# Two constant operand patterns of a Mamba-2 and spline-FFN layer, made by GpSimd at another point of the prologue

### Which function is being tuned?

```python
xn = layernorm(x)                                  # x: (2, 2048, 256) f32
# branch 1: Mamba-2 with 32 heads of 16, state 128
gate, hBC, dt = split(xn @ in_proj_w.T)
xs, B, C = split(silu(causal_conv(hBC)))
dt = clip(softplus(dt + dt_bias), 0, 100);  Ad = -exp(A_log) * dt
A_cum = cumsum(Ad)                                 # within a chunk
L = exp(A_cum[i] - A_cum[j])  for i >= j           # per head: differences, then exp
Y = (C B^T * L) @ (xs * dt) + decayed carry-in state + D * xs
attn = rmsnorm(Y * silu(gate)) * norm_w @ out_proj_w.T
# branch 2: weights interpolated (Catmull-Rom) from control points
gate_w, up_w, down_w = spline(gate_cp), spline(up_cp), spline(down_cp)
ffn = (silu(xn @ gate_w.T) * (xn @ up_w.T)) @ down_w.T
out = x + attn + ffn
```

### What does the change do?

The two patterns are made in another place of POOL's program: `segr` right after the spline's basis, once DVE has made `win_l` (`in_low`), and `segl` once PE has read the basis for the last time (`spline_psum`); both stand ahead of POOL's first operation on `a_neg`. `segr` gets memory of its own (8 KB more per partition). `segl` lies where `basis` was, which now stands first among the temporaries. The tiles behind it shift. The instructions themselves stay the same; SP still waits for five counts of `pattern`.

```diff
+        segr = sb("segr", [P, NQ, 2, 4 * P], BF16)
+
         with ExitStack() as early:
+            basis = sb("basis", [P, WROW], c=early)
             raw_in = sb("raw_in", [P, KT, NIN], c=early)
             raw_out = sb("raw_out", [P, XB, HID], c=early)
-            basis = sb("basis", [P, WROW], c=early)
...
+        segl = sb("segl", [P, 4, 2, ST], BF16)
         lm = sb("lm", [P, XB, 4 * P])
...
-        segr = sb("segr", [P, NQ, 2, 4 * P], BF16)
-        segl = sb("segl", [P, 4, 2, ST], BF16)
...
                                  rep(seg_of[rows, :], width), ALU.mult).then_inc(sm["basis_ready"], 1)
+            pool.wait_ge(sm["basis_ready"], 2)
+            pool.wait_ge(sm["in_low"], 1)
+            w = 4 * REP
+            link(Gp.tensor_tensor(own[:, 0:w], ident[:, 0:w], ident[:, 32:32 + w], ALU.add))
...
+            one = bass.AP(ones, 0, [[P, P], [0, 2 * NQ], [0, 4], [0, P]])
+            Gp.tensor_tensor(segr[:].rearrange("p q f (j l) -> p (q f) j l", j=4),
+                             bass.AP(own, 0, [[w, P], [0, 2 * NQ], [1, 4], [0, P]]), one,
+                             ALU.mult).then_inc(sm["pattern"], 1)
+
+            pool.wait_ge(sm["spline_psum"], 3 * SPLINE_UNITS)
+            link(Gp.memset(segl[:].rearrange("p n f t -> p (n f t)"), 0.0))
+            for n in range(4):
+                rows = slice(32 * n, 32 * n + 5 * REP)
+                Gp.memset(segl[rows, n, :, :].rearrange("p f t -> p (f t)"), -1.0).then_inc(sm["pattern"], 1)
+                pool.wait_ge(sm["pattern"], n + 2)
             pool.wait_ge(sm["set_act"], 1)
...
                     pool.wait_ge(sm["w_trans"], len(W_GROUPS))
                     Gp.memset(xpad[:].rearrange("p a b c -> p (a b c)"), 0.0).then_inc(sm["pad_zero"], 1)
-
-                    pool.wait_ge(sm["in_low"], 1)
-                    pool.wait_ge(sm["out_w"], XB)
-                    pool.wait_ge(sm["ld_const"], 16 * N_CONST)
-                    st.did(Gp.memset(segl[:].rearrange("p n f t -> p (n f t)"), 0.0))
...
-                    Gp.tensor_tensor(segr[:].rearrange("p q f (j l) -> p (q f) j l", j=4),
-                                     bass.AP(own, 0, [[w, P], [0, 2 * NQ], [1, 4], [0, P]]), one,
-                                     ALU.mult).then_inc(sm["pattern"], 1)
```

More of the change, by code:

```diff
@@ L1263, in _ @@
                                  rep(seg_of[rows, :], width), ALU.mult).then_inc(sm["basis_ready"], 1)
+            pool.wait_ge(sm["basis_ready"], 2)
+            pool.wait_ge(sm["in_low"], 1)
+            w = 4 * REP
+            link(Gp.tensor_tensor(own[:, 0:w], ident[:, 0:w], ident[:, 32:32 + w], ALU.add))
+            link(Gp.tensor_tensor(own[:, 0:w], own[:, 0:w], ident[:, 64:64 + w], ALU.add))
+            link(Gp.tensor_tensor(own[:, 0:w], own[:, 0:w], ident[:, 96:96 + w], ALU.add))
+            link(Gp.tensor_tensor(own[:, 0:4], own[:, 0:4], own[:, 4:8], ALU.add))
+            link(Gp.tensor_tensor(own[:, 0:4], own[:, 0:4], own[:, 8:12], ALU.add))
+            one = bass.AP(ones, 0, [[P, P], [0, 2 * NQ], [0, 4], [0, P]])
[8 more added lines that the diff above has]
+                pool.wait_ge(sm["pattern"], n + 2)
             pool.wait_ge(sm["set_act"], 1)
```

### Where does the old version spend its time?

One profiled execution on the slowest core, in us unless ns is written; L12 is line 12 of the kernel. 1 busy time (PEld: TensorE's weight loads), 2 busy tenths in 40 slices (PEclk: granted clock), 3 DMA queues, 4 the chain that ended last, 5 costly groups with the idle time before them and its releaser, 6 DMA issues.

```text
span 894.3 us, 14489 instructions
## 1 busy us (share of the span) xinstructions
PE 789.4 (88%) x5300; PEld 549.2 (61%) x5369; DVE 610.1 (68%) x975; ACT 535.5 (60%) x1029; POOL 285.4 (32%) x329
## 2 busy tenths in 40 slices
PE   0989828999899998999899998999899998999675
PEld 0478715668566775668566775668566775668334
DVE  6267617687578857687678857786768757776665
ACT  0474227673777547763777557763877457763782
POOL 4021804421434124421434124322334034322342
PEclk9999959999999999999999999999999999999998
DMA  4343010020200310030200410030200310030100
GB/s 150 142 166 55 1 33 1 8 44 15 72 1 9 56 44 29 8 48 10 73 1 8 57 53 19 10 50 7 71 1 9 57 49 1 8 52 6 48 1 23
DMA packets 33526, 33.42 MB, mean 37 GB/s; under 512 B 11312, under 2 KB 28464, under 8 KB 33072
## 3 DMA queue, kind: packets, MB, share of 16 engines
q1 hardware_dynamic: 33456, 32.50, 15.7%
HBM read 23.81 MB, written 8.68 MB: 36 GB/s over the span
## 4 chain that ended last, share of the span: by engine, by line
PE 74%; DVE 8%; ACT 6%; issue 5%; POOL 3%; SPq 2%; another core or an unknown queue 1%; DMA 1%; DVEq 0%; ACTq 0%; POOLq 0%
PE ps L557 30%; PE ps L579 17%; PE ps L617 8%; PE ps L598 4%; PE ps L748 4%; PE ps L756 3%; PE ps L517 2%; ACT lm L912 2%; PE ps L625 1%; DVE acc L1085 1%; DVE y L1073 1%; ACT lm L914 1%; PE ps L570 1%; DVE xnt_l L1096 1%
## 5 line engine op out<-in xcount | busy, mean ns | idle before, releaser
L912 ACT ACTIVATE lm<-ps 128x512 f32<-128x512 f32 x256 | 151.7, 592 | 143.8 <-PE ps L598 82.6
L384 DVE TENSOR_TENSOR lm<-lm,gm 128x512 f32<-128x512 f32 x200 | 144.7, 727 | 100.3 <-ACT lm L914 100.3
L914 ACT ACTIVATE lm<-lm 128x512 f32<-128x512 f32 x256 | 161.6, 631 | 8.0
L617 PE MATMUL ps<-lm,xpad 128*32 128x128 f32 x2048 | 109.0, 288 | 26.9 <-DVE y L1073 17.4
L1085 DVE SCALAR_TENSOR_TENSOR acc<-pre,cw,acc 128x512 f32<-128x512 f32 x144 | 123.1, 855 | 9.5 <-ACT halo L867 9.4
L579 PE MATMUL ps<-wdn,inter 128*128 128x256 f32 x512 | 121.7, 380 | 0.4
L384 POOL TENSOR_TENSOR lm<-lm,gm 128x512 f32<-128x512 f32 x56 | 73.4, 1311 | 131.6 <-ACT lm L914 131.5
L826 ACT ACTIVATE th<-ps 128x512 f32<-128x512 f32 x96 | 57.0, 594 | 95.2 <-PE ps L557 94.2
L557 PE MATMUL ps<-xnt_h,wgu_h 128*128 128x512 f32 x256 | 111.7, 436 | 1.2 <-DVE wgu_l L1056 1.2
L617 PEld LDWEIGHTS ps<-lm,xpad 128*32 128x32 f32 x2048 | 42.2, 109 | 105.5 <-issue 75.2
L579 PEld LDWEIGHTS ps<-wdn,inter 128*128 128x128 f32 x512 | 96.8, 190 | 14.1 <-issue 1.4
(11 more groups left out here) (177 smaller groups left out, 1285.2 us busy)
## 6 DMA issues: line engine op xcount, KB each, us to landing
e_sb<-e_rows SPq DMA_DIRECT2D x64, 128.0 KB, 5.0
xin<-in_hidden_states SPq DMA_DIRECT2D x16, 256.0 KB, 3.9
res<-in_hidden_states SPq DMA_DIRECT2D x16, 256.0 KB, 3.1
out<-res SPq DMA_DIRECT2D x16, 256.0 KB, 2.3
spline_w<-wv SPq DMA_DIRECT2D x3, 1032.0 KB, 5.1
segl<-a_parts SPq DMA_DIRECT2D x96, 8.0 KB
segr<-a_parts SPq DMA_DIRECT2D x96, 8.0 KB
raw_in<-in_in_proj_w SPq DMA_DIRECT2D x1, 1376.0 KB, 7.7
```

What stands on the lines that cost most here:

```text
L384: return eng.tensor_tensor(slot, slot, gm[:, k // G, :].unsqueeze(1).broadcast_to([P, 4, P]), ALU.mult)
L617: last = nc.tensor.matmul(py[32 * j:32 * j + 32, (g // 2) * P:(g // 2 + 1) * P], xpad[:, q % 2, head(g, j), :], lm[:, k % 4, j * P:(j + 1) ...
L912: nc.scalar.activation(slot, pseg[k % 2][:], ACT.Relu).then_inc(sm["seg_read"], 1)
L914: nc.scalar.activation(slot, slot, ACT.Exp, scale=-1.0).then_inc(sm["l_ready"], 1)
```

### How fast was the old version?

| | |
|---|---|
| median of 3 runs | 900.76 us (896.26 to 902.39) |
| the profiled execution | 896.12 us, span 894.3 us |
| busy: PE, DVE, ACT, POOL | 88%, 68%, 60%, 32% |
| PE busy, by tenths, slices 1 to 8 of 40 (22.4 us each) | 0 9 8 9 8 2 8 9 |
| granted clock of PE in the same slices | 9 9 9 9 9 5 9 9 |
| chain of waits, first 145 us: POOL segr, SyncE L473, SyncE L470 | 4.8%, 4.8%, 3.8% |

### What did the forecast say?

The prediction took TensorE's wait for the two patterns, between first and second stage, as the bound where the change acts. It summed 17 + 1.5 - 2, or 16.5 us, from 900.76 to about 884 us, range 878 to 890.

### Faster or slower?

Faster: a run takes 1.4% less time than it did.

Over six executions each, the changed kernel takes a median of 884.38 us (883.65 to 889.32) and the kernel before 898.51 us (895.47 to 902.39): a ratio of 0.9859, 95% interval 0.9833 to 0.9885, that is 12.7 us less (10.3 to 15.0). The profiled execution took 889.32 us, span 887.5 us. Executions of either kernel fall at two levels some 5 us apart (the kernels differ by about 12 us at either level) and the two profiles come from different ones, so neither the medians (14.1 us apart) nor the spans (894.3 and 887.5) should simply be subtracted. The stages are compared instead.

What follows compares the result with a forecast made beforehand.

Steps and rivals of the forecast that it cites:

- The main cause: Between first and second stage: TensorE no longer waits for patterns and loads, starting near 111 us instead of 127.97, about 17 us gained.
- The gross gain: At the second stage's start: 17 us of wait plus 1.5 us from faster first matmuls and VectorE's normalisation, before costs.
- The half microsecond from VectorE: First stage's end: the normalisation, 3.60 us beside POOL's memset, moves out of TensorE's way for perhaps half a microsecond.
- The clock: Second stage's start: the granted clock had fallen during the wait, so the first matmuls should gain about 1 us more.
- the cost in the prologue: FFN weights: segr product holds L1044's addition, gate weights some 6 us later, up weights perhaps 1 us late; 2 us charged with segl memsets.
- The step that was wrong in kind: At 46 to 54 us: the segl memsets could hold VectorE's taps and splits for another microsecond.
- The rival: Prologue: three spline round trips stall, weights 20 us late, seg loads past 110 us: about 904 us; slower by over 1%: 0.01.

### Why was the prediction right, and where a term was off?

**The main cause.** The kernel takes 12.7 us less because TensorE no longer waits for the two patterns between the first and the second stage. Before, TensorE stood idle for 17.6 us there, until the last of 24 small loads had landed; those could not be issued until POOL had written the constant patterns (at 112.1 us), and SyncE needed 13.4 us to issue them. With the patterns made early that wait is gone: in the changed kernel SyncE issues the loads from 87.97 to about 102 us, and the stage starts at 116.96 us, right behind the tail that ends the first one. This is shown from both sides. The changed kernel with its loads held again until 115.83 us started the stage at 131.68 us and took 902.97 us, all of the gain and 4 us more; with only one of the two patterns (`segl`) made early, the loads were issued 6.95 us sooner, the stage began 6.9 us sooner, and the kernel took 7.0 us less (ratio 0.9922).

**The gross gain was sized right.** It was forecast as 17 us of wait, 1 us of clock and half a microsecond of VectorE, 18.5 in all. With the changed kernel's one cost removed (two memsets in place of the product), the stage started 17.3 us earlier and the kernel took 18.5 us less (ratio 0.9794). The half microsecond from VectorE is not seen by itself: there the first stage's tail ended at 110.58 us, before at 110.37.

**The clock.** The granted clock stood at 0.50 from 116 to 132 us of the kernel before, at the end of the idle stretch and just behind it, and the eight transposes that open the stage took 1.92 us; afterwards it was 1.00 there and they took 1.04. But it fell to 0.50 in the changed kernel's new wait too (56 to 60 us), where sixteen transposes took 3.36 us instead of 2.36. In the changed kernel the clock's gain was thus about given back. Two rows of the view by stretches show it, the first from the kernel before, the second from the changed one: window, length, busy time (us) of PE, PEld, DVE, ACT and POOL with the number of instructions, granted clock, DMA share, GB/s.

```profile
116.00:120.00 4.00, 0.00 (x0) 0.00 (x0) 0.00 (x0) 0.00 (x0) 0.00 (x0) 0.50 0.06 14
...
56.00:60.00 4.00, 0.83 (x4) 0.83 (x5) 0.00 (x0) 0.00 (x0) 2.17 (x5) 0.50 1.02 366
```

**The step that was mis-sized: the cost in the prologue.** The prediction charged 2 us: it said that the segr product would hold VectorE's addition to the FFN's gate weights for some 6 us, that those had about that much slack, and that the up weights behind them would come a microsecond late. The hold came as forecast: 6.22 us instead of 0.43. The gate weights did have the slack: TensorE began on them at 50.13 us without a wait (49.35 before). The up weights did not: TensorE waited 7.1 us for them, and the first stage's last transposes came 6.5 us later (5.6 without the 0.9 us by which that execution began later). The net time gives the same: 18.5 us gross, 12.7 measured, so about 6 us of cost. That the time forecast, 884 us, came out as 884.38 is in part luck: the gain forecast was 16.5 us, 3.8 more than measured, and 2 us of that are hidden because the kernel before had a median of 900.76 us when the forecast was made and 898.51 over all six runs. The product by itself, added to the kernel before, cost 6.4 us (ratio 1.0071, 3.4 to 9.2 us).

What the estimate left out is the order of SyncE's queue. Each of the FFN's three weight matrices goes to DRAM in one layout and comes back in another, and SyncE's program waits for a matrix's store to land before it issues that matrix's load, and only then turns to the next matrix. Its issues in the kernel before (first three rows) and in the changed one (`gz` takes the gate weights, `raw_in` the up weights):

```profile
36.94 0.36 SPq L424 DMA_DIRECT2D gz<-spline_w  x1
39.83 0.34 SPq L417 DMA_DIRECT2D spline_w<-wv  x1
44.99 0.36 SPq L424 DMA_DIRECT2D raw_in<-spline_w  x1
...
43.21 0.36 SPq L425 DMA_DIRECT2D gz<-spline_w  x1
43.62 0.58 SPq L418 DMA_DIRECT2D spline_w<-wv  x1
52.52 0.36 SPq L425 DMA_DIRECT2D raw_in<-spline_w  x1
```

The store of the up weights, issued at 39.83 us before, was issued at 43.62, and within 0.4 us of the gate weights' load: the two 1 MB transfers ran together, and the store took 8.9 us instead of 5.2. (It took 8.7 to 8.9 us in all three kernels that issued the two 0.4 us apart, 5.2 to 5.3 in the three that issued them 2.7 to 2.9 us apart.) The load of the up weights was therefore issued at 52.52 us instead of 44.99. TensorE asked for them at about 52 us, when that load was only being issued. A late transfer met another one and came out later still.

**The step that was wrong in kind, without weight.** The prediction let any long POOL operation hold VectorE's work on SBUF, and so charged a microsecond for the segl memsets. They held nothing there: the addition of two SBUF operands that began 0.46 us into the 3.51 us memset took 0.43 us, and a multiply-add of the convolution beside the smaller memsets took 0.75 us, as before. The row it had generalised from, 3.60 us for a normalisation beside the same memset, is another kind of operation, a TENSOR_SCALAR with one full SBUF tensor as input and two values per partition; with POOL idle it took 0.41 us in the changed kernel. The Trainium skill's page "SBUF — State Buffer", section "Who interferes with whom", draws this line: a VectorE instruction with two SBUF inputs contends with a GpSimd instruction that reads SBUF, not with one that only writes it, while `tensor_scalar` can enter 2-port modes, and an instruction in such a mode contends with GpSimd. The traces agree: the addition took 6.22 us beside the product, which reads SBUF, and 0.43 us beside memsets of the same total length, and the TENSOR_SCALAR took 3.60 us beside a memset. In which mode that one ran, no run shows.

**The rival.** As the strongest way to a slower time the prediction named that the weights' three ways to DRAM and back stall one behind the other, the weights come 20 us late and the 24 loads are pushed past 110 us. They did stall, by 6.6 us at the up weights, and the loads were still issued by about 102 us, 14 us ahead of the stage's start; so it cost a third of the gross gain and not the sign.

### What carries over to other kernels?

Work that is off the critical path at one place is not free at another: before moving a long GpSimd operation, look up what VectorE does meanwhile and who waits for that, above all an addition of two SBUF operands beside a GpSimd product (6.22 us here instead of 0.43). When a transfer slips, follow the queue behind it, transfer by transfer, to the moment its last user asks, and check which other transfer it will then run beside; the slack of the first is not the slack of the second. A constant that a chain of small loads waits for should be written long before the chain is due, because here every microsecond of its delay reached the next stage.

### What did the runs show of the hardware that was not expected?

A 7.01 us GpSimd product held a 0.43 us VectorE addition that began a microsecond after it until its own end, while 7.0 us of GpSimd memsets over the same tile left it at 0.43 us. A normalisation by TENSOR_SCALAR, with a single full SBUF tensor as input, took 0.41 us with GpSimd idle and was held by either: 3.60 us beside a memset of 3.52 us, 7.49 us for two of them beside the product. A 1 MB store to DRAM took 8.9 us when a 1 MB load had been issued 0.4 us ahead of it, and 5.2 us when the load was 2.9 us ahead. And where TensorE waited 7.1 us, from 52.05 to 59.17 us, the granted clock stood at 0.50, the lower of its two levels, from 56 to 60 us; from 60 to 64 us it was 0.74 on average, and 1.00 in the stretch behind.
